# Two local-attention layers: a round's work in another order on three engines, and rotary tables scaled block by block

### Which function is being tuned?

```python
def _layer(x, wqkv, qs, ksc, wo, lg, lb, w1, b1, w2, b2):
    h = shift_token(x)
    q, k, v = jnp.split(h @ wqkv, 3, axis=-1)       # 8 heads of 64
    q = l2norm(q) * qs
    k = l2norm(k) * ksc
    q, k = rotary_xpos(q, k)                        # v*cos*scale + rotate_half(v)*sin*scale
    o = local_attention(q, k, v)                    # windows of 64, keys of two windows
    x = x + o @ wo
    h = shift_token(x)
    h = (h - mu) / jnp.sqrt(var + 1e-05) * lg + lb
    a, g = jnp.split(h @ w1 + b1, 2, axis=-1)
    h = a * jax.nn.gelu(g, approximate=False)
    return x + h @ w2 + b2

x = L0_attn_x
x = x + _L0_attn_ref(_layernorm(x), ...)
x = x + _L0_ffn_ref(_layernorm(x), ...)             # for l in range(2): x = _layer(x, ...)
```

### What was edited?

On PE, the turn of the even probabilities moves ahead of the second turn of q and k, the turn of the odd ones ahead of the value projection, and `values` and `project_out` come before the early feed-forward steps. ACT follows the same order. On VectorE the plain rotary product comes before the exchanged one; the residual of tile i-5 is added in the round that projects it, and the sums of squares come last. The scaling of the tables for layer 1 is cut into pieces of 4 tiles, two after each block's residual on POOL; the wait for the table DMA stays where it was.

```diff
-            for i in range(ROUNDS - 1):
+            for i in range(ROUNDS):                       # PE
                 if i < T:
                     project(i, 0)
                 if 0 <= i - LAG_T < T:
                     turn(i - LAG_T, 0)
                 if i < T:
                     project(i, 1)
+                if 0 <= i - LAG_P < T:
+                    turn_probs(2 * (i - LAG_P))
                 if 0 <= i - LAG_T < T:
                     turn(i - LAG_T, 1)
                 if 0 <= i - LAG_S < T:
                     scores(i - LAG_S)
-                if 0 <= i - LAG_V < T:
-                    turn_probs(2 * (i - LAG_V))
+                if 0 <= i - LAG_P < T:
+                    turn_probs(2 * (i - LAG_P) + 1)
                 if 0 <= i - LAG_T < T:
                     project_values(i - LAG_T)
-                if 0 <= i - LAG_V < T:
-                    turn_probs(2 * (i - LAG_V) + 1)
                 if 0 <= i - LAG_O < T:
                     turn_out(i - LAG_O)
                 if turns_x(i):
                     turn_x(turns_x(i))
+                if 0 <= i - LAG_V < T:
+                    values(i - LAG_V)
+                if 0 <= i - LAG_O < T:
+                    project_out(i - LAG_O)
                 if i == T + 2:
                     shift_tokens(0)
                 if i == T + 3:
...
                 if i == T + 4:
                     hidden(0, 0)
-                if 0 <= i - LAG_V < T:
-                    values(i - LAG_V)
-                if 0 <= i - LAG_O < T:
-                    project_out(i - LAG_O)
...
                 if i < T:                                 # ACT
                     square(i)
+                if 0 <= i - LAG_P < T:
+                    copy_probs(2 * (i - LAG_P))
                 if 0 <= i - LAG_T < T:
                     copy_k(i - LAG_T)
-                if 0 <= i - LAG_V < T:
-                    copy_probs(2 * (i - LAG_V))
+                if 0 <= i - LAG_P < T:
+                    copy_probs(2 * (i - LAG_P) + 1)
                 if 0 <= i - LAG_T < T:
                     copy_values(i - LAG_T)
-                if 0 <= i - LAG_V < T:
-                    copy_probs(2 * (i - LAG_V) + 1)
...
             if layer + 1 < LAYERS:                        # POOL
                 pool.wait_ge(s_tab, 32)
-                for i in range(2):
-                    scale_table(pool, w, layer + 1, i).then_inc(s_scaled, 1)
-                pool.wait_ge(s_scaled, 2)
             for b in range(NB):
...
                 ins.then_inc(s_res, 1)
+                if layer + 1 < LAYERS:
+                    for i in range(2):
+                        scale_table(pool, w, layer + 1, i, tiles).then_inc(s_scaled, 1)
+            if layer + 1 < LAYERS:
+                pool.wait_ge(s_scaled, 2 * NB)
...
             for i in range(ROUNDS):                       # VectorE
-                if 0 <= i - LAG_O - 1 < T:
-                    add(i - LAG_O - 1)
+                if i < T:
+                    plain_part(i)
                 if i < T:
                     exchange(i)
-                    plain_part(i)
                 if 0 <= i - LAG_S < T:
                     row_max(i - LAG_S)
+                if 0 <= i - LAG_O < T:
+                    copy_out(i - LAG_O)
+                if 0 <= i - LAG_V < T:
+                    divide(i - LAG_V)
+                if 0 <= i - LAG_O < T:
+                    add(i - LAG_O)
+                if i < T:
+                    sums(i)
                 if i == T + 2:
                     shift_stats(0)
                 if i == T + 3:
                     normalise_shifted(0)
-                if 0 <= i - LAG_O < T:
-                    copy_out(i - LAG_O)
-                if i < T:
-                    sums(i)
-                if 0 <= i - LAG_V < T:
-                    divide(i - LAG_V)
-                if i == T + 3:
                     shift_stats(1)
```

More of the change, by code:

```diff
@@ L815, in close_gpsimd @@
             if b % 2 == 0:
-                scale_table(pool, w, 0, b // 2).then_inc(s_scaled, 1)
+                scale_table(pool, w, 0, b // 2, slice(0, T)).then_inc(s_scaled, 1)
             tiles = slice(TPB * b, TPB * (b + 1))
@@ L867, in layers, with scale_table @@
             run_layer(nc, part, a, keep, w, layer, out, close if layer == 0 else None)
-def scale_table(pool, w, layer, i):
-    t4 = w["tab"][:, i, :, :, :]
-    return pool.tensor_tensor(t4, t4, w["qks"][:, layer, :, :].unsqueeze(1).to_broadcast([P, T, 2, LD]), ALU.mult)
+def scale_table(pool, w, layer, i, tiles):
+    t4 = w["tab"][:, i, tiles, :, :]
+    return pool.tensor_tensor(t4, t4, w["qks"][:, layer, :, :].unsqueeze(1).to_broadcast(list(t4.shape)), ALU.mult)
 def run_layer(nc, ctx, a, keep, w, layer, out, close):
@@ L930, in turns_x @@
         return i // TPB + 1 if i % TPB == 1 and i // TPB + 1 < NB else 0
-    LAG_T, LAG_S, LAG_V, LAG_O = 2, 3, 4, 5
+    LAG_T, LAG_S, LAG_P, LAG_V, LAG_O = 2, 3, 4, 4, 5
     shift, x, rstd, mv = w["shift"], keep["x"], keep["rstd"], keep["mv"]
@@ L1283, in _ @@
             copy_h(0)
-            for i in range(ROUNDS - 1):
+            for i in range(ROUNDS):
                 if 0 <= i - LAG_T < T:
@@ L1367, in exchange @@
             def exchange(t):
-                dve.wait_ge(s_sq, t + 1)
-                if close and t == 0:
-                    dve.wait_ge(close["scaled"], 2)
                 if t >= 2:
@@ L1381, in plain_part @@
             def plain_part(t):
+                dve.wait_ge(s_sq, t + 1)
+                if close and t == 0:
+                    dve.wait_ge(close["scaled"], 2)
                 if t >= 2:
```

### What did one profiled run look like?

One profiled execution on the slowest core, in us unless ns is written; L12 is line 12 of the kernel. 1 busy time (PEld: TensorE's weight loads), 2 busy tenths in 40 slices (PEclk: granted clock), 3 DMA queues, 4 the chain that ended last, 5 costly groups with the idle time before them and its releaser, 6 DMA issues. The chain is left out here.

```text
span 948.6 us, 20148 instructions
## 1 busy us (share of the span) xinstructions
PE 843.9 (89%) x7836; PEld 458.4 (48%) x7836; DVE 688.5 (73%) x1416; ACT 576.5 (61%) x1245; POOL 313.4 (33%) x219
## 2 busy tenths in 40 slices
PE   4868898999899999999897799999498589999887
PEld 2334333433333333343494366666465256666655
DVE  6768899989899999984047877675363687676563
ACT  4653475788388888889811577666222376767522
POOL 5320000000000000000025997783421798877131
PEclk9976797999799999999955999999799899999999
DMA  5000000000000000000060111112100011111001
GB/s 178 1 1 2 1 2 2 1 2 1 2 2 1 2 2 1 2 2 3 4 247 0 23 36 36 24 35 70 50 1 1 12 35 28 32 36 33 10 12 34
DMA packets 16642, 22.94 MB, mean 24 GB/s; under 512 B 2810, under 2 KB 10276, under 8 KB 16036
## 3 DMA queue, kind: packets, MB, share of 16 engines
q1 hardware_dynamic: 16548, 21.66, 8.0%
HBM read 12.22 MB, written 1.05 MB: 14 GB/s over the span
## 5 line engine op out<-in xcount | busy, mean ns | idle before, releaser
L678 DVE TENSOR_REDUCE max_part<-ps 128x1 f32<-128x512 f32 (+3 forms) x640 | 342.9, 604 | 25.8 <-PE ps L539 12.2
L634 ACT ACTIVATE probs<-ps 128x512 f32<-128x512 f32 (+3 forms) x640 | 289.4, 550 | 65.6 <-PE ps L571 38.0
L555 PE MATMUL ps<-k_stack,q_stack 48*128 48x512 bf16 (+3 forms) x640 | 166.9, 377 | 5.5 <-ACT probs L634 2.0
L571 PE MATMUL ps<-q_stack,k_stack 50*128 50x512 bf16 (+3 forms) x640 | 165.4, 367 | 6.1 <-DMA q_stack<-max_rows 4.5
L586 PE MATMUL ps<-probs,v_rows 128*32 128x512 f32 (+3 forms) x1280 | 155.0, 557 | 2.6 <-ACT early L640 1.6
L661 POOL CAST max_high<-max_neg 128x16 bf16<-128x16 f32 x16 | 3.1, 196 | 367.7 <-DVE max_neg L685 367.7
L1327 POOL TENSOR_TENSOR norms_l<-norms_l,minus_half 128x16 f32<-128x16 f32 x32 | 93.1, 2910 | 14.0 <-DVE norms_l L1395 12.7
L555 PEld LDWEIGHTS ps<-k_stack,q_stack 48*128 48x128 bf16 x640 | 48.9, 98 | 91.9 <-DVE max_part L678 42.6
L1377 DVE TENSOR_TENSOR early<-ps,xpos_tab 128x512 f32<-128x512 f32 x64 | 41.3, 686 | 70.4 <-ACT early L1221 67.4
L1321 POOL TENSOR_TENSOR early<-early 128x1024 f32<-128x1024 f32 x32 | 75.5, 2361 | 48.4 <-DVE early L1385 48.4
L571 PEld LDWEIGHTS ps<-q_stack,k_stack 50*128 50x128 bf16 x640 | 47.7, 95 | 88.9 <-DVE max_part L678 39.3
(11 more groups left out here) (120 smaller groups left out, 1421.9 us busy)
## 6 DMA issues: line engine op xcount, KB each, us to landing
v_shifted<-v_l SPq DMA_DIRECT2D x62, 130.0 KB, 2.3
xpos_tab<-in_xpos SPq DMA_DIRECT2D x4, 1024.0 KB, 7.8
early<-in_rope SPq DMA_DIRECT2D x4, 512.0 KB, 8.4
wqkv<-in_wqkv SPq DMA_DIRECT2D x1, 1536.0 KB
x_rows<-in_x SPq DMA_DIRECT2D x4, 256.0 KB, 3.9
q_stack<-max_rows SPq DMA_DIRECT2D x64, 2.0 KB
out<-x_rows SPq DMA_DIRECT2D x4, 256.0 KB, 2.3
w<-in_w SPq DMA_DIRECT2D x1, 682.0 KB
```

The costliest lines, as they stand in the source:

```text
L555: mm = pe.matmul(dst, qs[own(par), pair, t // TPB, t % TPB * P:(t % TPB + 1) * P], ks[own(par), pair, c, 0:keys], start=True, stop=not diag)
L571: mm = pe.matmul(dst, ks[own_with_max(par), pair, kt // TPB, kt % TPB * P:(kt % TPB + 1) * P], qs[own_with_max(par), pair, q, off:BLK], st ...
L634: act.activation(probs[:, s % DEPTH, j // 2, par, 0:BLK - off], ps[:, plan.slot_bank[plan.score_slot[s][j]], 0:BLK - off], ACT.Exp, scale= ...
L678: dve.tensor_reduce(mpart[:, t % 2, 2 * par + pair % 2, c:c + 1], ps[:, plan.unit_bank[n], 0:width(n)], X_AXIS, ALU.max).then_inc(s_smr, 1)
```

### What were the times without the change?

| what | value |
|---|---|
| time, median of 3 runs | 950.75 us |
| span of the profiled execution | 948.6 us |
| PE, DVE, ACT, POOL busy | 89%, 73%, 61%, 33% |
| rotary add of POOL (L1321), 32 times, first and last start | 517.8 us, 867.2 us |
| one round in the steady part of layer 0, from one rotary add to the next | 598.76 to 607.66 us |
| tenths of busy time of PE, slices 29 and 30 of 40 | 4, 9 |
| granted clock of PE in the same slices, tenths | 7, 9 |
| final store, issue to landing, median | 2.3 us |

### What was predicted before the run?

The prediction took the table-scaling wait at the end of layer 0 and, in steady rounds, a nearly full PE and an unshortened chain as the bounds: 950.75 - 11 - 2.5 = 937.2 us, range 931.5 to 942.5.

### What happened to the run time?

Change in run time: -1.2%.

| | before | after |
|---|---|---|
| time, median (4 runs each) | 951.17 us | 939.7 us |
| ratio, 95% interval | | 0.988 (0.9866 to 0.9894) |
| span of the profiled execution | 948.6 us | 937.9 us |
| mean granted clock of PE | 0.924 | 0.922 |

The kernel is 1.2% faster, 11.4 us by the ratio. The forecast was 937.2 us with a range of 931.5 to 942.5.

A forecast was written before the change was run, and what follows sets the result against it.

The forecast's parts named there:

- the forecast's first step: End of layer 0: POOL's 8.96 us table scaling delays the first inverse deviation, VectorE stands 8.90 us; pieces remove this.
- The size of that gain, forecast at 11 us: End of layer 0: 90.3 us against layer 1's 78, difference 12 us from wait and low clock; 11 us taken off.
- the 1 us set aside: End of layer 0: 1 us of the 12 us difference left for scaling pieces that meet VectorE.
- The steady rounds, forecast at 0.1 us each over 24 rounds: Steady rounds of 8.90 us: only about 0.1 us per round comes free, 2.5 us over some 24 full rounds.
- The chain named: Steady round: second projection, square, two rotary products, row maximum, copy of turned output, output projection; claimed to keep its length.
- the 0.34 us between the end of the copy and the projection: Steady round: copy ends at 609.24, PE starts the output projection at 609.58; counted in the chain that keeps its length.
- The last rounds, forecast at about 0: Last rounds: values and output projection fill the inverse-deviation wait, but the first hidden product stops hiding the last output copy.
- The rival, slower at about 956 us: Late sums delay squares 0.5 us over 32 rounds, pieces delay every feed-forward block; about 956 us; slower: chance 0.03.

### Why the forecast held, and which of its steps did not

**The main cause.** The scaling of layer 1's rotary tables, 8.96 us on POOL, stood in front of the inverse deviation that VectorE, and PE behind it, waited for: PE stood 9.87 us before the first turn of a normalised tile. Cut into pieces behind each block's residual, it left that path: the stretch from the last square of layer 0 to the first of layer 1 fell from 98.41 to 88.54 us, 9.87 of the 10.7 us between the two traces. Of the rest, 3.0 us are steady rounds; 3.2 us were lost in the first rounds and at the end (2.5 and 0.75), and 1.1 us won ahead of the first square, where the change moves no work. With the tables scaled in pieces, those of block 0 moved one block on, and the order of before, the kernel was 10.2 us faster with everything else as before (ratio 0.9893), its stretch 88.43 us; with the new order alone it was 4.4 us faster (ratio 0.9954; 2.4 us by the medians) and that stretch stayed at 98.80 us. So the forecast's first step, that this wait is the gain, was right.

**The size of that gain, forecast at 11 us.** It was 9.9 us. The forecast took the end of layer 1 before, at full clock and without scaling, as what layer 0 would become, put the difference at 12 us, and set 1 us aside for pieces that meet VectorE. From the last square to the start of the last residual, layer 0 took 93.2 us and layer 1 81.7 before, so the difference was 11.5, and the forecast had taken 0.5 us too much. After, layer 0 took 83.4 and layer 1 82.4. So the 1 us set aside was right: layer 0 is 1.0 us longer than layer 1, which has no pieces, and PE's wait for its first turn is 3.07 us there against 2.28. The other 0.7 us is the step from 81.7 to 82.4 in layer 1, which the new order alone makes too (82.4). With it PE comes to the first turn earlier and waits longer, and a half clock follows, which the forecast had thought gone. These are PE's waits for the first turn of layer 0, before and after:

```profile
682.56 0.69 PE L1121 MATMUL ps<-ident,early 128*128 128x128 f32 x2 [9.87 <-DVE early L1444]
```

```profile
674.71 0.66 PE L1121 MATMUL ps<-ident,early 128*128 128x128 f32 x4 [3.07 <-DVE early L1446]
```

And these are PE's windows around them, from 32 us behind the last square of layer 0, before (length, busy time with the number of matmuls, granted clock as a share of full speed, DMA share and rate):

```profile
core 0: us, PE busy (x), PEclk, DMA share, GB/s
671.62:679.62 8.00, 1.06 (x8) 0.81 0.00 0
679.62:687.62 8.00, 5.06 (x32) 0.50 0.01 2
687.62:695.62 8.00, 6.58 (x49) 0.84 0.00 0
```

and after:

```profile
core 0: us, PE busy (x), PEclk, DMA share, GB/s
671.26:679.26 8.00, 4.14 (x29) 0.83 0.00 0
679.26:687.26 8.00, 6.51 (x16) 0.75 0.00 0
687.26:695.26 8.00, 7.74 (x46) 1.00 0.00 0
```

The clock still fell from 2.4 to 1.2 GHz (from 1.00 to 0.50 in the column PEclk; 0.50 in the 4 us from 679.26) behind a wait of PE of 3.07 us for the first normalised block, and the first hidden products ran at half speed. The Trainium skill (TensorE: Matmul & The Clock Gate, "What's actually happening") describes a gate that gives half the pulses to an array that has idled. The rows agree in part: waits of 9.87 us before, 3.07 after and 2.29 with the pieces alone in the order of before were all followed by 0.50, and one of 0.62 us, with block 0's pieces moved on, by 1.00. But in that last run a wait of 2.65 us for block 1's turn was followed by 1.00 too (PE was busy for 3.53 of the 4 us up to 683.44). And with VectorE, or PE and ACT, put back to the old order in the rounds up to 15, the same wait of 3.07 us was followed by a longer stretch of low clock (0.65, 0.71, 0.79 and 0.68, 0.68, 0.79 in the three windows) and the seam took 92.8 and 93.3 us. So the length of the wait alone does not set what it costs, and the 88.5 us of the new kernel, the same in two traces, was not a thing that the forecast could know: with 93 us there, the time would have been about 944 us (an estimate, 939.7 and the 4.7 us between the two stretches), outside the forecast's range. That part of the hit was luck. What sets the length of the low clock was not settled.

**The steady rounds, forecast at 0.1 us each over 24 rounds.** The chain named was the right one: second projection, square, two rotary products, row maximum, copy, output projection. The term was mis-sized: the common round fell by 0.22 us (8.90 to 8.68), and two times nine rounds by 3.0 us, since one or two of each nine did not gain. Besides, the round in which PE first turns probabilities fell from 8.32 to 7.20 us in each layer, 2.2 us in all, which the forecast did not name. So the order's own gain in the rounds was about 5 us and not 2.5. The forecast kept the 0.34 us between the end of the copy and the projection as part of the chain; with the earlier values it was 0.13 us. The two halves of the order work together: with VectorE alone put back the round was 8.79 us, with PE and ACT alone put back 8.90 us.

**The last rounds, forecast at about 0.** In layer 1 the stretch behind the last square grew by 0.75 us. The forecast named two effects, values and output projection that fill the wait, and a first hidden product that no longer hides the last output copy, and set them equal. With values and output projection pulled ahead, PE's wait for the first turn there grew from 1.22 to 2.28 us, and its granted clock now falls behind it (0.51 and 0.64 in two successive 4 us windows, 1.00 before), which the forecast had not reckoned with.

**What was not forecast.** The first rounds of layer 0 took 2.3 us more, although the round from square 4 to square 5 gained 1.1 us; rounds 1 and 2 took 3.2 us more. That was not the order: squares 0 to 6 took 47.96 us with the order of before and the pieces alone, whose code there is that of before (45.24 us), and 45.28 us with the new order alone. The rounds that are long come with a low clock: in the 9 us from 528 us on the granted clock averaged 0.90 before, 0.71 after and 0.73 with the pieces alone, and 1.00 with the order alone. Which rounds get the full clock while the pipeline fills differs from one execution to the next: the same kernel took 47.54 and 46.50 us in two traces. So these 2.3 us are scatter, and with 1.1 us won ahead of the first square they are luck, bad and good, in the measured total.

**The rival, slower at about 956 us,** had the late sums of squares hold up every square. They do not: in a steady round after, the sum ended at 602.57 + 1.21 us, and the next square started at 604.52, released by PE's projection:

```profile
602.57 1.21 DVE L1394 TENSOR_REDUCE norms_l<-early 128x16 f32<-128x1024 f32 x1
...
604.52 1.03 ACT L1221 ACTIVATE early<-ps 128x1024 f32<-128x1024 f32 x1 [0.26 <-PE ps L1005]
```

But another way to lose the gain was real, and not foreseen: with PE and ACT put back to the old order in rounds 4 to 15 alone, everything else as after, the kernel took 953.04 us, level with before. Of the 13.6 us between its trace and that of after, 5.0 lie in the rounds 4 to 15. The rest went with a lower granted clock (0.911 against 0.922) in stretches whose code had not changed. What exactly tips the clock there was not settled.

### What carries over to other kernels?

Work on a side engine that nobody needs soon belongs behind the small operation that the critical engines wait for, even on an engine that is busy a third of the time. A wait on the path can cost more than its length when PE's clock falls behind it (8.90 us of VectorE's wait were worth 10.0 us of the stretch here), so price it by comparing with a stretch of the same work that has no such wait, and look at the granted clock of both. Look, too, at what the postponed work meets in its new place: pieces of 1.2 us beside the first block's normalisation gave back about 3 us of 10, while larger ones beside the second block's stretched VectorE as well, but the clock stayed full and the stretch came out 10 us shorter.

### What did the runs show of the hardware that was not expected?

- An operation of VectorE on 128x64 elements in SBUF with two scalars (the normalisation) takes 0.30 us alone. With POOL at work on SBUF tensors beside it, it took 1.04 to 1.15 us in the kernel with the pieces alone and once 2.13 us in the one with block 0's pieces moved on, ending with POOL's operation each time; the same operation reading PSUM takes 0.33 us in both cases. The Trainium skill (SBUF — State Buffer, "SBUF: two separate sides") says that the port pair which VectorE and GpSimd share is "an exclusive lock, not a bandwidth split", which GpSimd's operations and some of VectorE's take for the whole instruction. The rows agree: with the pieces alone, three of the first four operations on SBUF waited out one instruction of POOL each.
- What a wait does to PE's clock is not given by its length. In one order of work, a wait of 1.22 us in front of the first turn left the clock at 1.00, and one of 2.29 us was followed by 0.50 until some 13 us behind its end; but one of 2.65 us in front of block 1's turn left it at 1.00, and one and the same wait of 3.07 us was followed by a shorter or a longer stretch of low clock in kernels that differ by little elsewhere. Six kernels that differ by little had granted means from 0.911 to 0.929, and the five of them with the scaling in pieces took 88.4 to 93.3 us from the last square of layer 0 to the first of layer 1.
